# More gathers beside the first dense pass of a graph network, and VectorE's work there in halves and quarters

## The chip, the cores and the metric

One core of a Trainium2 chip runs the kernel. The time is that of the device, in microseconds, of one execution; lower is better. The engines are PE (TensorE), DVE (VectorE), ACT (ScalarE), POOL (GpSimd) and SP (SyncE, which here only issues transfers).

## The reference, cut to what matters

There are 100000 nodes with 64 features and 25000 edges. The node features are normalised, clipped and put through a block that gathers the rows at both ends of each edge, adds the weighted rows up at the other end, and feeds mi, mo and the node's own row to four dense layers. Two graph convolutions follow.

```python
h = jnp.maximum(_layernorm(x, axis=-1), 0.0)
mi = segment_sum(ew * h[start], end, num_segments=n)
mo = segment_sum(ew * h[end], start, num_segments=n)
h = jnp.concatenate([mi, mo, h], axis=1)
for W, b, g, be in layers:                      # four dense layers, 64 wide
    h = jnp.tanh(_layer_norm(h @ W + b, g, be))
x = x + h
h = jnp.maximum(_layernorm(x, axis=-1), 0.0)
x = x + _L1_gnn_ref(h, ...)                     # two convolutions over the same edges
```

## The kernel before, in words

The work runs in stages, each written out per engine; semaphores tie the engines together and each engine works through its own list in order.

**The first dense pass.** The node table lies in 128 partitions with 782 columns of 64 values. It is worked through in `NB` = 25 blocks of 32 columns (128 x 2048 values, 1 MB; the last block has 14 columns). `pre_x` has three buffers. For each block SP loads x (L325); VectorE sums each row (L688), makes the mean (L689) and subtracts it (L691), which is `p_front`; ScalarE squares the block (L1058, `p_squares`); VectorE sums the squares (L696) and makes the inverse standard deviation in eleven small instructions (L699, `newton`), then clips and scales in four quarters of 512 columns (L704), which is `p_back`; PE transposes each quarter (L1250) and multiplies by the own-row part of the first layer's weights (L1256, L1258); ScalarE evicts both (L1050); SP stores the result to `y_tab` (L329). VectorE's order is p_front(m+1), p_back(m), so the sums of block m+2 stand behind the four normalise quarters of block m. SP's order is: wait for all four transposes of block m, load block m+3 into the buffer that they free, wait for the evictions of m, store m.

**The gathers beside it.** An edge group is four columns of 128 edges; each column has two ends, so a group needs eight indirect gathers of 128 rows from x. The gathers go into `area`, which has room for all 49 groups. GpSimd issues them (L537). The gathers of the first `AHEAD` = 25 groups are issued during the dense pass and wait only for the indices; then GpSimd waits for the last store of the pass.

**The edge stage.** For each column GpSimd adds two blocks of 128 rows into `y_tab` by indirect scatters (L543). At every second column it waits for the values of that pair (`a_vals`, from ScalarE) and for all scatters of earlier columns to have landed (`a_scattered`); the rest of the gathers is spread behind the pairs:

```python
if t % 2 == 0:
    waits((S["a_vals"], t // 2 + 1), (S["a_scattered"], 32 * t))
for e in range(2):
    a_scatter(t, e)
...
upto = 2 * GT * AHEAD + (t + 1) * 2 * (ECOL - GT * AHEAD) // (ECOL - 16)
```

VectorE, PE and ScalarE make the values of a group from its gathered rows (`a_group`); ScalarE's buffer holds the values of two groups. The four dense layers start when all scatters have landed.

Of the kernel before, what the change touches and what calls it, by code (L numbers as in the profile page):

```python
# [25 lines left out]
ALU = mybir.AluOpType  # L26
ACT = mybir.ActivationFunctionType
AX = mybir.AxisListType

N, E, D = 100000, 25000, 64  # L30
# [7 lines left out]
GC = 8  # L38
W = GC * D
GT = 4  # L40
EG = ECOL // GT
Q = 4
BW = Q * W
BLK = 32
NB = (NCOL + BLK - 1) // BLK
# [1 line left out]
STREAM = [(NB + 1) // 2, NB // 2]  # L47
TURNS = STREAM[0] + 1
FIRST_SPARE = N + PN
AHEAD = 25  # L50
C_AHEAD = (5, 10)
UC = 16
UW = UC * D
# [11 lines left out]
def wait(eng, sem, value):  # L65

    if isinstance(value, int) and value <= 0:
        return
    eng.wait_ge(sem, value)
# [31 lines left out]
def landed(k, m):  # L101

    return 16 * k + 16 + (16 if isinstance(m, int) and m == NB - 1 else 0)
# [67 lines left out]
def gnn_kernel(nc, x, src, dst, attr, ew, mlp, conv, out, y_tab, x1_tab, agg_tab):  # L171
    ctx = ExitStack()
    with ctx:
        def sb(name, shape, dt=F32):
            return ctx.enter_context(nc.sbuf_tensor(name, shape, dt))

        def sem(name):
            return ctx.enter_context(nc.semaphore(name))
# [72 lines left out]
        for name in ("l_x1", "l_r", "l_a2"):  # L251
# [9 lines left out]
        pre_x = [blk[0], blk[1], e_buf[:, 0:2, :].rearrange("p a w -> p (a w)")]  # L261
        s_t = e_buf[:, 0, 0:8 * P].rearrange("p (h i) -> p h i", h=2)
        a_same = [blk[h][0:P, 0:16 * P].rearrange("p (c i) -> p c i", c=4) for h in range(2)]
        pre_sq = e_buf[:, 2:4, :].rearrange("p a w -> p (a w)")
# [12 lines left out]
        f_stat = sb("f_stat", [128, 7, BLK])  # L277
# [7 lines left out]

        names = """act_step pool_passed w_zero edges_ready pads_zero pads_ready w_ready consts iota_done loads_ends loads_edges loads_g loads_w zero_tile
            agg_clear dve_step
            p_x0 p_x1 p_x2 p_xc p_sq p_ss p_nrm p_xt p_ht p_z p_ze p_stored
            key_ready a_rows0 a_rows1 a_xc a_sq a_hw a_r a_same a_t a_ts a_v a_vals a_sidx a_scattered
            m_x00 m_x01 m_x10 m_x11 m_y0 m_y1 m_z0 m_z1 m_zsq0 m_zsq1 m_zss0 m_zss1  # L290
            m_rstd0 m_rstd1 m_zn0 m_zn1 m_zt0 m_zt1 m_h0 m_h1 m_back0 m_back1 m_out0 m_out1 m_stored0
# [6 lines left out]
        S = {name: sem(name) for name in names}  # L298
# [32 lines left out]
        def b8(ap):  # L331

            return ap.unsqueeze(2).to_broadcast([ap.shape[0], ap.shape[1], D])

        def cols(ap):
            return ap.rearrange("p (c d) -> p c d", d=D)
# [166 lines left out]
        def _(pool):  # L503
# [45 lines left out]
            ahead = [(t, e) for t in range(ECOL) for e in range(2)]  # L549
            for t, e in ahead[:2 * GT * AHEAD]:  # L550
                a_gather(t, e)
            pool.wait_ge(S["p_stored"], landed(NB - 1, NB - 1))
            left = 2 * GT * AHEAD
            for t in range(ECOL):
# [100 lines left out]
        def newton(step, var, y, t):  # L655

            v = nc.vector
            step(v.tensor_scalar(out=y.bitcast(I32), in0=var.bitcast(I32), scalar1=-0.5, scalar2=MAGIC,
                                 op0=ALU.mult, op1=ALU.add))
            for _ in range(3):  # L660
                step(v.scalar_tensor_tensor(out=t, in0=y, scalar=-0.5, in1=y, op0=ALU.mult, op1=ALU.mult))  # L661
                step(v.tensor_tensor(out=t, in0=t, in1=var, op=ALU.mult))  # L662
                step(v.scalar_tensor_tensor(out=y, in0=t, scalar=1.5, in1=y, op0=ALU.add, op1=ALU.mult))
# [7 lines left out]
        def _(dve):  # L671
            v = nc.vector
            step, back = Steps(dve, S["dve_step"]), Steps(dve, S["dve_back"])
# [9 lines left out]
            dve.wait_ge(S["iota_done"], 3)  # L683
            v.tensor_copy(spare[:, :, :], spare_i[:, :, :]).then_inc(S["w_zero"], 1)

            def p_front(m):
                dve.wait_ge(S[f"p_x{m % 3}"], landed(m // 3, m))
                step(v.tensor_reduce(out=f_stat[:, 0, :], in_=cols(pre_x[m % 3]), axis=AX.X, op=ALU.add))  # L688
                step(v.tensor_scalar(out=f_stat[:, 0, :], in0=f_stat[:, 0, :], scalar1=1.0 / D, scalar2=None,  # L689
                                     op0=ALU.mult))  # L690
                v.tensor_tensor(out=cols(pre_x[m % 3]), in0=cols(pre_x[m % 3]), in1=b8(f_stat[:, 0, :]),  # L691
                                op=ALU.subtract).then_inc(S["p_xc"], 1)

            def p_back(m):
                dve.wait_ge(S["p_sq"], m + 1)
                v.tensor_reduce(out=f_stat[:, 2, :], in_=cols(pre_sq), axis=AX.X, op=ALU.add)\  # L696
                    .then_inc(S["p_ss"], 1)
                dve.wait_ge(S["p_ss"], m + 1)
                step(v.tensor_scalar(out=f_stat[:, 3, :], in0=f_stat[:, 2, :], scalar1=1.0 / D, scalar2=EPS,  # L699
                                     op0=ALU.mult, op1=ALU.add))  # L700
                newton(step, f_stat[:, 3, :], f_stat[:, 4, :], f_stat[:, 5, :])
                for q in range(Q):
                    part = cols(pre_x[m % 3][:, q * W:(q + 1) * W])
                    v.scalar_tensor_tensor(out=part, in0=part, scalar=0.0, in1=b8(f_stat[:, 4, q * GC:(q + 1) * GC]),  # L704
                                           op0=ALU.max, op1=ALU.mult).then_inc(S["p_nrm"], 1)

            p_front(0)
            dve.wait_ge(S["loads_w"], 16 * N_LOADS_W)
            step(v.tensor_reduce(out=w_sum[:, :], in_=w_raw[:, :, :], axis=AX.X, op=ALU.add))
            step(v.tensor_scalar(out=w_mean[:, :], in0=w_sum[:, :], scalar1=1.0 / D, scalar2=None, op0=ALU.mult))  # L710
# [14 lines left out]
                                 op0=ALU.mult))  # L725
            for k in (1, 2):
                step(v.scalar_tensor_tensor(out=b_sel[:, k], in0=b_part[:, k], scalar=ident[0:3, k:k + 1],
                                            in1=b_sel[:, k - 1], op0=ALU.mult, op1=ALU.add))
# [3 lines left out]

            for m in range(NB):
                if m + 1 < NB:
                    p_front(m + 1)
                p_back(m)

            dve.wait_ge(S["loads_ends"], 64)
            dve.wait_ge(S["pads_ready"], 3)
# [3 lines left out]
                                   in1=end_f[:, :, FULL], op0=ALU.mult, op1=ALU.add).then_inc(S["edges_ready"], 1)  # L743
# [127 lines left out]
            for i in range(2):  # L871
# [107 lines left out]
                for m in range(NB - 1):  # L979
# [4 lines left out]
                    else:  # L984
# [12 lines left out]
                                op0=ALU.mult).then_inc(S["bn_ready"], 1)  # L997
# [5 lines left out]
                                     op0=ALU.mult))  # L1003
# [3 lines left out]
                                     op0=ALU.max, op1=ALU.add))  # L1007
# [4 lines left out]
                                op=ALU.subtract).then_inc(S["bn_done"], 1)  # L1012
# [7 lines left out]
            for m in range(NB):  # L1020
                dve.wait_ge(S[f"f_in{m % 4}"], 48 * (m // 4 + 1) + (48 if m == NB - 1 else 0))
                v.tensor_tensor(out=cols(l_a2[m % 4]), in0=cols(l_a2[m % 4]),  # L1022
                                in1=bn_s[:, 1, 0, :].unsqueeze(1).to_broadcast([128, BLK, D]),
                                op=ALU.mult).then_inc(S["f_p"], 1)
# [6 lines left out]
        def _(act):  # L1031
            a = nc.scalar
            step = Steps(act, S["act_step"])
# [15 lines left out]
            def copy(o, i_):  # L1049
                return a.activation(o, i_, ACT.Copy)  # L1050

            def group_of(table, n):
                return table[:, :, bass.ds(GT * n, GT)]

            def p_squares(m):
                act.wait_ge(S["p_xc"], m + 1)
                wait(act, S["p_ss"], m)
                a.activation(pre_sq, pre_x[m % 3], ACT.Square).then_inc(S["p_sq"], 1)  # L1058

            def p_evict_t(m, q):  # L1060
# [4 lines left out]
            def p_evict_z(m, q):  # L1065
                act.wait_ge(S["p_z"], Q * m + q + 1)
                wait(act, S["p_stored"], 16 * m)
                copy(pre_z[:, q * W:(q + 1) * W], psum[4 + q][:, :]).then_inc(S["p_ze"], 1)

            p_squares(0)  # L1070
            for m in range(NB):
                if m + 1 < NB:
                    p_squares(m + 1)
                for q in range(Q + 1):
                    if q < Q:
                        p_evict_t(m, q)
                    if q:
                        p_evict_z(m, q - 1)

            act.wait_ge(S["edges_ready"], 1)  # L1080
            act.wait_ge(S["p_ss"], NB)
            copy(e_key[:, 0], group_of(end_f, 0)).then_inc(S["key_ready"], 1)

# [393 lines left out]
```

## Time and profile before

| | before |
|---|---|
| median of 3 runs | 4455.2 us (4453.67 to 4465.34) |
| the profiled execution | 4467.42 us, span 4465.0 us |
| granted TensorE clock, mean | 0.759 of full speed |
| busy: PE, DVE, ACT, POOL | 2963.0, 2876.0, 1505.4, 2839.4 us |
| HBM read and written | 308.52 and 193.83 MB |

Busy time is the sum of the instructions of an engine as the profiler saw them. In rows in order of time the first number is the start in us from the start of the span, the second the length; "x4" says that four instructions in a row were merged; what stands in brackets is the idle time of the engine before the row and what ended it.

### The profile page before, as it was taken

What the parts mean: (1) busy time and instruction counts of PE and PEld (TensorE: products, weight loads), DVE (VectorE), ACT (ScalarE), POOL (GpSimd) and SP (SyncE); (2) the same over time, 40 slices, a digit from 0 to 9 for tenths busy, and PEclk for the clock granted to TensorE, in tenths of its full rate; (3) what the DMA queues carried; (4) which work ended last, traced back from release to release, by engine and by line L of the source; (5) the groups of instructions that cost most, each with busy time, mean ns of one, the idle gap of its engine ahead of it and who ended that gap; (6) DMA issues with size and microseconds to landing.
All of it is one profiled execution on the core that took longest, in us unless ns stands there. A gap on an engine that the chain in (4) does not pass through costs nothing. (4 is left out here: it accounts for less than half of the span.)

```text
span 4465.0 us, 51955 instructions
## 1 busy us (share of the span) xinstructions
PE 2963.0 (66%) x14556; PEld 1983.4 (44%) x14556; DVE 2876.0 (64%) x5759; ACT 1505.4 (34%) x2642; POOL 2839.4 (64%) x3177
## 2 busy tenths in 40 slices
PE   5775444444444888888755555655677777776799
PEld 4553222222224666666544444444644444443533
DVE  8988666666654666667454545544377787777354
ACT  4541111111113666666433333333233343333200
POOL 7757888888874333333278777777777777777000
PEclk9887767776767999989855555555877787777899
DMA  5542222222223543453222222222744444454799
GB/s 169 203 155 18 19 19 19 19 19 19 19 17 117 187 174 129 163 186 134 83 40 35 36 36 35 36 37 36 277 104 118 118 127 116 114 168 128 279 421 385
DMA packets 238863, 503.96 MB, mean 113 GB/s; under 512 B 146192, under 2 KB 146704, under 8 KB 204944
## 3 DMA queue, kind: packets, MB, share of 16 engines
q1 hardware_dynamic: 87400, 438.00, 25.8%
q0 software_dynamic: 150528, 64.35, 15.2%
q8 instruction: 49, 0.80, 0.1%
q14 instruction: 78, 0.64, 0.0%
q10 hardware_dynamic: 808, 0.17, 0.0%
HBM read 308.52 MB, written 193.83 MB: 113 GB/s over the span
## 5 line engine op out<-in xcount | busy, mean ns | idle before, releaser
L627 POOL DMA_INDIRECT agg_tab<-v_buf,to_i x392 | 653.6, 1667 | 211.2 <-issue 147.5
L543 POOL DMA_INDIRECT y_tab<-v_buf,to_i x392 | 637.0, 1625 | 180.8 <-issue 126.5
L1288 PE MATMUL bank<-blk,e_buf 128*64 128x512 f32 x784 | 284.5, 890 | 534.3 <-DVE e_buf L788 534.3
L1050 ACT ACTIVATE v_buf<-bank 128x256 f32<-128x256 f32 (+1 forms) x296 | 134.4, 455 | 1201.7 <-DMA agg_tab<-v_buf,to_i 513.2
L537 POOL DMA_INDIRECT area<-in_x,end_i x392 | 431.8, 1102 | 120.6 <-issue 113.9
L620 POOL DMA_INDIRECT area<-agg_tab,end_i x392 | 421.0, 1074 | 121.5 <-issue 118.4
L620 POOL DMA_INDIRECT area<-x_tab,end_i x392 | 393.9, 1005 | 130.2 <-issue 111.5
L806 DVE TENSOR_REDUCE m_stat<-area 128x8 f32<-128x512 f32 x400 | 266.0, 681 | 296.1 <-ACT area L1118 287.2
L1250 PE MATMUL bank<-ident,area 128*128 128x128 f32 x2000 | 291.8, 298 | 187.2 <-DVE area L813 187.1
L1288 PEld LDWEIGHTS bank<-blk,e_buf 128*64 128x64 f32 x784 | 86.1, 201 | 697.9 <-issue 638.1
L578 POOL TENSOR_SCALAR m_stat<-m_stat 128x32 f32<-128x32 f32 (+1 forms) x400 | 95.8, 240 | 467.8 <-DVE m_stat L806 399.3
L1377 PE MATMUL bank<-ident,e_buf 128*128 128x128 f32 x392 | 101.2, 407 | 393.6 <-DVE e_buf L909 248.8
L1258 PE MATMUL bank<-w_blk,area 128*128 128x128 f32 x2400 | 352.2, 290 | 0.0
L1250 PEld LDWEIGHTS bank<-ident,area 128*128 128x128 f32 x2000 | 246.8, 153 | 222.0 <-DVE area L813 134.8
L1258 PEld LDWEIGHTS bank<-w_blk,area 128*128 128x128 f32 x2400 | 294.7, 193 | 69.3 <-issue 69.3
L1137 ACT ACTIVATE area<-bank,shift,gain 128x512 f32<-128x512 f32 x400 | 290.8, 778 | 92.7 <-PE bank L1250 84.7
L765 DVE TENSOR_TENSOR blk<-bank,e_key 128x2048 f32<-128x2048 f32 x98 | 224.1, 2287 | 60.2 <-PE bank L1238 60.2
L1238 PE MATMUL bank<-ident,e_key 128*128 128x128 f32 x1568 | 254.6, 315 | 7.3 <-DVE bn_s L1011 5.4
L1118 ACT ACTIVATE area<-bank 128x512 f32<-128x512 f32 x300 | 179.2, 597 | 232.9 <-PE bank L1258 232.9
L1238 PEld LDWEIGHTS bank<-ident,e_key 128*128 128x128 f32 x1568 | 239.7, 229 | 37.8 <-issue 31.1
L1377 PEld LDWEIGHTS bank<-ident,e_buf 128*128 128x128 f32 x392 | 64.8, 203 | 419.9 <-DVE e_buf L909 263.4
L1409 PE MATMUL bank<-msg,same 128*128 128x64 f32 x1568 | 238.0, 316 | 0.0
(197 smaller groups left out, 6432.2 us busy)
## 6 DMA issues: line engine op xcount, KB each, us to landing
agg_tab<-wide SPq DMA_DIRECT2D x52, 992.0 KB, 12.0
area<-y_tab SPq DMA_DIRECT2D x48, 1024.0 KB, 7.5
y_tab<-wide SPq DMA_DIRECT2D x24, 1024.0 KB, 4.2
area<-in_x SPq DMA_DIRECT2D x24, 1024.0 KB, 8.2
x_tab<-area SPq DMA_DIRECT2D x24, 1024.0 KB, 4.3
blk<-agg_tab SPq DMA_DIRECT2D x24, 1024.0 KB, 7.3
blk<-x_tab SPq DMA_DIRECT2D x48, 512.0 KB, 3.6
blk<-agg_tab SPq DMA_DIRECT2D x48, 512.0 KB
```

What stands on the lines that cost most here:

```text
L537: g.indirect_dma_start(out=area[0:P, (2 * t + e) * D:(2 * t + e + 1) * D], out_offset=None, in_=x[0:N, :], in_offset=bass.IndirectOffsetOn ...
L543: g.indirect_dma_start(out=y_tab[:, :], out_offset=bass.IndirectOffsetOnAxis(ap=to_i[:, e, t:t + 1], axis=0), in_=vals[:, t // GT % 2, t % ...
L620: g.indirect_dma_start(out=area[0:P, (2 * t + e) * D:(2 * t + e + 1) * D], out_offset=None, in_=(x1_tab if i == 0 else agg_tab[0])[0:N, :] ...
L627: g.indirect_dma_start(out=agg_tab[i][:, :], out_offset=bass.IndirectOffsetOnAxis(ap=to_i[:, 0, t:t + 1], axis=0), in_=vals[:, (i * EG + t ...
L765: v.tensor_tensor(out=a_same[h].rearrange("p (e k) i -> p e k i", e=2), in0=psum[h][0:P, 0:4 * P].unsqueeze(1).unsqueeze(1).to_broadcast([ ...
L806: v.tensor_reduce(out=m_stat[:, u, 0, q * GC:(q + 1) * GC], in_=cols(z_sq[u][:, q * W:(q + 1) * W]), axis=AX.X, op=ALU.add).then_inc(S[f"m ...
L1137: a.activation(h_t[u][:, q * W:(q + 1) * W], psum[4 * u + q][:, :], ACT.Tanh, bias=shift[:, l:l + 1], scale=gain[:, l:l + 1]).then_inc(S[f ...
L1238: return t_.matmul(bank[0:P, at_c:at_c + P], e_key[:, b, e, k:k + 1].to_broadcast([P, P]), idp, start=True, stop=True)
L1250: last = t_.transpose(bank[:, a * 128:(a + 1) * 128], source[:, q * W + a * 128:q * W + (a + 1) * 128], ident[:, :])
L1258: last = t_.matmul(bank[:, a * 128:(a + 1) * 128], source[:, q * W + a * 128:q * W + (a + 1) * 128], w_blk[:, l, :], start=False, stop=(a ...
L1288: last = t_.matmul(psum[2 + h][e * D:(e + 1) * D, 0:4 * P], hw[:, b, 2 * h + k, 1 - e, :], a_same[h][:, 2 * e + k, :], start=k == 0, stop= ...
L1409: last = t_.matmul(psum[6][0:P, k * D:(k + 1) * D], same[:, b, k // 2 * 2 + j, k % 2 * P:(k % 2 + 1) * P], msg[:, b, k // 2 * 2 + j, :], s ...
```

## The change

31 instead of 25 groups are gathered ahead. VectorE's work in the dense pass is cut: the sums of x into quarters, one behind each normalise quarter of two blocks before; centre and the sums of squares into halves that alternate. So an instruction with one input from SBUF (a sum) stands between any two large ones with two inputs (centre, normalise). ScalarE's waits count halves instead of wholes.

```diff
-AHEAD = 25
+AHEAD = 31
...
-            def p_front(m):
-                dve.wait_ge(S[f"p_x{m % 3}"], landed(m // 3, m))
-                step(v.tensor_reduce(out=f_stat[:, 0, :], in_=cols(pre_x[m % 3]), axis=AX.X, op=ALU.add))
-                step(v.tensor_scalar(out=f_stat[:, 0, :], in0=f_stat[:, 0, :], scalar1=1.0 / D, scalar2=None,
+            def x_sums(m, q):
+                if q == 0:
+                    dve.wait_ge(S[f"p_x{m % 3}"], landed(m // 3, m))
+                v.tensor_reduce(out=f_stat[:, 0, q * GC:(q + 1) * GC], in_=cols(pre_x[m % 3][:, q * W:(q + 1) * W]),
+                                axis=AX.X, op=ALU.add).then_inc(S["p_sum"], 1)
+
+            def x_means(m):
+                dve.wait_ge(S["p_sum"], Q * (m + 1))
+                step(v.tensor_scalar(out=f_stat[:, 1, :], in0=f_stat[:, 0, :], scalar1=1.0 / D, scalar2=None,
                                      op0=ALU.mult))
...
+            def centre(m, h):
+                part = cols(pre_x[m % 3][:, h * 2 * W:(h + 1) * 2 * W])
+                v.tensor_tensor(out=part, in0=part, in1=b8(f_stat[:, 1, h * 2 * GC:(h + 1) * 2 * GC]),
                                 op=ALU.subtract).then_inc(S["p_xc"], 1)
...
+            def square_sums(m, h):
                 dve.wait_ge(S["p_sq"], m + 1)
+                v.tensor_reduce(out=f_stat[:, 2, h * 2 * GC:(h + 1) * 2 * GC],
+                                in_=cols(pre_sq[:, h * 2 * W:(h + 1) * 2 * W]), axis=AX.X, op=ALU.add)\
                     .then_inc(S["p_ss"], 1)
...
-            p_front(0)
+            for q in range(Q):
+                x_sums(0, q)
+            x_means(0)
+            for h in range(2):
+                centre(0, h)
+            for q in range(Q):
+                x_sums(1, q)
             dve.wait_ge(S["loads_w"], 16 * N_LOADS_W)
...
             for m in range(NB):
                 if m + 1 < NB:
-                    p_front(m + 1)
-                p_back(m)
+                    x_means(m + 1)
+                for h in range(2):
+                    if m + 1 < NB:
+                        centre(m + 1, h)
+                    square_sums(m, h)
+                inv_stds(m)
+                for q in range(Q):
+                    normalise(m, q)
+                    if m + 2 < NB:
+                        x_sums(m + 2, q)
...
             def p_squares(m):
-                act.wait_ge(S["p_xc"], m + 1)
-                wait(act, S["p_ss"], m)
+                act.wait_ge(S["p_xc"], 2 * (m + 1))
+                wait(act, S["p_ss"], 2 * m)
```

`inv_stds` and `normalise` hold the lines L699 to L705 of `p_back` as they were.

## Rows read from the trace of the kernel before

**Rows 1.** The page: busy time, share of the span and instructions of each engine.

```profile
PE 2963.0 (66%) x14556; PEld 1983.4 (44%) x14556; DVE 2876.0 (64%) x5759; ACT 1505.4 (34%) x2642; POOL 2839.4 (64%) x3177
```

**Rows 2.** Busy us by stretch, count in brackets; last PE clock, DMA share, GB/s.

```profile
153.00:177.00 24.00, 18.16 (x104) 13.72 (x104) 23.04 (x39) 12.84 (x18) 18.91 (x17) 0.86 0.57 195
318.00:348.00 30.00, 15.79 (x95) 10.54 (x95) 17.51 (x45) 6.22 (x14) 0.00 (x0) 0.83 0.17 61
400.00:600.00 200.00, 98.00 (x482) 54.60 (x480) 144.45 (x389) 25.36 (x59) 164.65 (x117) 0.69 0.27 19
```

**Rows 3.** VectorE in order of time, one block of the dense pass.

```profile
152.65 2.54 DVE L704 SCALAR_TENSOR_TENSOR blk<-blk,f_stat 128x512 f32<-128x512 f32 x4
155.11 2.27 DVE L688 TENSOR_REDUCE f_stat<-blk 128x32 f32<-128x2048 f32 x1
157.63 2.29 DVE L691 TENSOR_TENSOR blk<-blk,f_stat 128x2048 f32<-128x2048 f32 x1
159.84 2.28 DVE L696 TENSOR_REDUCE f_stat<-e_buf 128x32 f32<-128x2048 f32 x1
...
164.62 2.53 DVE L704 SCALAR_TENSOR_TENSOR e_buf<-e_buf,f_stat 128x512 f32<-128x512 f32 x4
```

**Rows 4.** GpSimd in order of time: the first gather, and three beside that block.

```profile
4.43 1.17 POOL L537 DMA_INDIRECT area<-in_x,end_i  x1 [1.27 <-DMA end_i<-in_src]
...
158.21 2.53 POOL L537 DMA_INDIRECT area<-in_x,end_i  x1 [0.30 <-issue]
161.05 0.94 POOL L537 DMA_INDIRECT area<-in_x,end_i  x1 [0.30 <-issue]
...
164.81 1.31 POOL L537 DMA_INDIRECT area<-in_x,end_i  x1 [0.31 <-issue]
```

**Rows 5.** Gathers of 35 to 301 us: count, busy us, mean ns, idle before.

```profile
L537 POOL DMA_INDIRECT area<-in_x,end_i x179 | 212.3, 1186 | 54.7 <-issue 54.7
```

**Rows 6.** GpSimd by line, 380 to 1298 us, columns as before.

```profile
L543 POOL DMA_INDIRECT y_tab<-v_buf,to_i x348 | 566.8, 1629 | 106.0 <-issue 106.0
L537 POOL DMA_INDIRECT area<-in_x,end_i x186 | 189.4, 1018 | 56.7 <-issue 51.5 <-DMA y_tab<-v_buf,to_i 5.2
```

**Rows 7.** GpSimd in order of time: first scatters of four pairs.

```profile
348.39 1.64 POOL L543 DMA_INDIRECT y_tab<-v_buf,to_i  x1 [46.80 <-ACT v_buf L1050]
...
1286.81 1.91 POOL L543 DMA_INDIRECT y_tab<-v_buf,to_i  x1 [0.30 <-issue]
...
1298.48 1.62 POOL L543 DMA_INDIRECT y_tab<-v_buf,to_i  x1 [0.30 <-issue]
...
1308.60 1.55 POOL L543 DMA_INDIRECT y_tab<-v_buf,to_i  x1 [2.40 <-issue]
```

**Rows 8.** GpSimd's scatters by line, 1305 us to the last one.

```profile
L543 POOL DMA_INDIRECT y_tab<-v_buf,to_i x29 | 45.3, 1564 | 23.7 <-issue 16.2 <-ACT v_buf L1050 4.9 <-DMA y_tab<-v_buf,to_i 2.5
```

**Rows 9.** VectorE's waits, 500 to 1280 us: total us, times, longest.

```profile
DVE tiny L779 <- ACT e_buf L1087: 158.5, 37, 6.5
```

**Rows 10.** VectorE in order of time, before the loop over the blocks.

```profile
15.07 0.49 DVE L709 TENSOR_REDUCE w_sum<-w_raw 128x5 f32<-128x320 f32 x1 [2.12 <-DMA w_raw<-in_L_gnn_W]
...
23.48 2.26 DVE L688 TENSOR_REDUCE f_stat<-blk 128x32 f32<-128x2048 f32 x1
```

**Rows 11.** The block buffers' transfers in the dense pass, issue to landing.

```profile
DMA to landing us min/median/max: 3.1/4.9/7.5
```

**Rows 12.** SP's queue in order of time: loads of x.

```profile
2.74 0.80 SPq L325 DMA_DIRECT2D blk<-in_x  x2
...
160.95 0.33 SPq L325 DMA_DIRECT2D blk<-in_x  x1
...
170.49 0.33 SPq L325 DMA_DIRECT2D e_buf<-in_x  x1
```

**Rows 13.** PE in order of time: transposes of two quarters of that block.

```profile
153.39 1.97 PE L1250 MATMUL bank<-ident,blk 128*128 128x128 f32 x8 [4.03 <-DVE blk L704]
```

**Rows 14.** VectorE in order of time, the end of the dense pass.

```profile
329.42 1.71 DVE L747 MEMSET wide<- 128x1984 f32 x1 [10.70 <-DMA y_tab<-wide]
```

More of the change, by code:

```diff
@@ L287, in gnn_kernel @@
             agg_clear dve_step
-            p_x0 p_x1 p_x2 p_xc p_sq p_ss p_nrm p_xt p_ht p_z p_ze p_stored
+            p_x0 p_x1 p_x2 p_sum p_xc p_sq p_ss p_nrm p_xt p_ht p_z p_ze p_stored
             key_ready a_rows0 a_rows1 a_xc a_sq a_hw a_r a_same a_t a_ts a_v a_vals a_sidx a_scattered
@@ L684, in _, with inv_stds @@
             v.tensor_copy(spare[:, :, :], spare_i[:, :, :]).then_inc(S["w_zero"], 1)
-            def p_front(m):
-                dve.wait_ge(S[f"p_x{m % 3}"], landed(m // 3, m))
-                step(v.tensor_reduce(out=f_stat[:, 0, :], in_=cols(pre_x[m % 3]), axis=AX.X, op=ALU.add))
-                step(v.tensor_scalar(out=f_stat[:, 0, :], in0=f_stat[:, 0, :], scalar1=1.0 / D, scalar2=None,
+            def x_sums(m, q):
[6 more added lines that the diff above has]
+                step(v.tensor_scalar(out=f_stat[:, 1, :], in0=f_stat[:, 0, :], scalar1=1.0 / D, scalar2=None,
                                      op0=ALU.mult))
-                v.tensor_tensor(out=cols(pre_x[m % 3]), in0=cols(pre_x[m % 3]), in1=b8(f_stat[:, 0, :]),
+            def centre(m, h):
+                part = cols(pre_x[m % 3][:, h * 2 * W:(h + 1) * 2 * W])
+                v.tensor_tensor(out=part, in0=part, in1=b8(f_stat[:, 1, h * 2 * GC:(h + 1) * 2 * GC]),
                                 op=ALU.subtract).then_inc(S["p_xc"], 1)
-            def p_back(m):
+            def square_sums(m, h):
                 dve.wait_ge(S["p_sq"], m + 1)
-                v.tensor_reduce(out=f_stat[:, 2, :], in_=cols(pre_sq), axis=AX.X, op=ALU.add)\
+                v.tensor_reduce(out=f_stat[:, 2, h * 2 * GC:(h + 1) * 2 * GC],
+                                in_=cols(pre_sq[:, h * 2 * W:(h + 1) * 2 * W]), axis=AX.X, op=ALU.add)\
                     .then_inc(S["p_ss"], 1)
-                dve.wait_ge(S["p_ss"], m + 1)
+            def inv_stds(m):
+                dve.wait_ge(S["p_ss"], 2 * (m + 1))
                 step(v.tensor_scalar(out=f_stat[:, 3, :], in0=f_stat[:, 2, :], scalar1=1.0 / D, scalar2=EPS,
@@ L701, in p_back, with normalise @@
                 newton(step, f_stat[:, 3, :], f_stat[:, 4, :], f_stat[:, 5, :])
[L702 to L705, printed above, removed]
-            p_front(0)
+            def normalise(m, q):
+                part = cols(pre_x[m % 3][:, q * W:(q + 1) * W])
+                v.scalar_tensor_tensor(out=part, in0=part, scalar=0.0, in1=b8(f_stat[:, 4, q * GC:(q + 1) * GC]),
+                                       op0=ALU.max, op1=ALU.mult).then_inc(S["p_nrm"], 1)
+            for q in range(Q):
[5 more added lines that the diff above has]
+                x_sums(1, q)
             dve.wait_ge(S["loads_w"], 16 * N_LOADS_W)
@@ L1080, in _ @@
             act.wait_ge(S["edges_ready"], 1)
-            act.wait_ge(S["p_ss"], NB)
+            act.wait_ge(S["p_ss"], 2 * NB)
             copy(e_key[:, 0], group_of(end_f, 0)).then_inc(S["key_ready"], 1)
```

## The prediction, made before the change was run

> **What bounds the kernel now.** I read the page first: over the whole span no engine is full; PE, VectorE and GpSimd are each busy about two thirds of it [rows 1]. Such a mean says nothing about a change in one stage, so I took the busy time by stretches next. It shows two stages with different limits [rows 2]. In a 24 us stretch of the first dense pass VectorE is busy 23.04 us; GpSimd runs 17 instructions there. In the edge stage behind it (400 to 600 us) VectorE has 144 of 200 us, GpSimd 165 us, and GpSimd adds 0.30 us between any two of its DMAs, 117 times: it has no free time. So the dense pass is VectorE's and the edge stage is GpSimd's. The change lengthens the one and takes work from the other, and the sum is the difference.
>
> The dense pass in order of time: one block of 32 columns is normalise (4 quarters), sum of x, mean, centre, sum of squares, ten small instructions, and the next normalise begins 164.62 - 152.65 = 11.97 us later [rows 3]. VectorE waits for nothing between. Beside it GpSimd gathers. An undisturbed gather takes 0.94 us and 0.30 us to the next; one that begins 0.58 us into the 2.29 us centre takes 2.53 us, and one that begins inside the first normalise quarter takes 1.31 us [rows 4]. So a gather is held until the VectorE instruction with two SBUF inputs is over. Long sums with one input hold nothing. The mean gather is 1.186 us + 0.305 us of gap = 1.49 us [rows 5] where 1.25 would be possible.
>
> The edge stage: GpSimd issues four scatters per pair of columns and then two or three gathers (192 gathers over 90 pairs; then 8 pairs with none). A scatter is 1.629 + 0.305 = 1.93 us, a gather 1.018 + 0.305 = 1.32 us [rows 6], so a pair with two gathers is 4 x 1.93 + 2 x 1.32 = 10.4 us and one with three 11.7 us (the row: 1286.81 to 1298.48). 78 x 10.38 + 12 x 11.70 = 950 us, which is 348.39 to 1298.48 [rows 7]. In the last pairs, without gathers, the period is still some 9.5 us ((45.3 + 23.7) x 4 / 29), because 2.4 us of waiting stands where gathers stood [rows 7, 8]. That is the heart of the forecast: **a gather in a pair is partly free, since it fills a wait for the last scatter to land.**
>
> **What the change gives in the edge stage.** 48 gathers move ahead. 144 are left for the 90 pairs, by the formula 1.6 per pair: 54 pairs with two and 36 with one. Twelve pairs go from three to two: 12 x 1.32 = 15.8 us, certain while two gathers still outlast the wait (2 x 1.32 = 2.65 us against 2.4). 36 pairs go from two to one: bounds are 0 and 1.32 us each. With one gather the pair is four scatters (7.73 us, their last gap of 0.30 us taken out) and some 2.45 us until the landing: 9.88 us, a gain of 0.50. I take this, as the tail shows the wait directly: 36 x 0.50 = 18.0 us. Together **-33.8 us**; bounds 15.8 and 63.3 us. VectorE can supply the faster pace: it waits 158.5 us over 37 groups there, 4.3 us in a group of 20.8 [rows 9], and the new group takes about 20.
>
> **What it costs in the dense pass.** Per block VectorE gets five more large instructions: x sums four instead of one, centre and square sums two each. What a cut costs is seen in normalise: four quarters of 512 span 2.54 us where one instruction of 2048 takes 2.29 us [rows 3]. That is 0.08 us per cut; from start to start (2.46 for four, 2.21 for one) the same. I take 0.07, since one completion wait behind the sum is also saved: 5 x 0.07 = 0.35 us, 24 blocks: **+8.4 us**, the period 12.32 us. Bounds: nothing, and the 0.16 us that these two durations give as an instruction's fixed part, (4 x 0.69 - 2.29) / 3, which is 5 x 0.16 x 24 = 19 us.
>
> Ahead of the loop something is saved. VectorE ends centre 0 at 12.95 us and idles to 15.07 for the weights [rows 10]. The x sums of block 1, which cost 2.3 us at 23.48, now stand in that gap. They need 2.5 us and push the weights by 0.6 us, so the mean of block 1 starts about 1.6 us sooner: **-1.6 us**. Block 1 must have landed by 13.2 us: issued by 3.5 [rows 12], the slowest landing 7.5 us [rows 11], so it has.
>
> The new order also has a **wait that was not there**. x sums of block m+2 now stand behind the first normalise quarter of block m, 1.85 us earlier than the sum stood; queued behind them on VectorE are the other three quarters, for which the transposes wait. The block's load is issued by SP when the transposes of block m-1 are over. In every other block the load goes out late, since PE and ScalarE are slower through it: normalise at 152.65, load at 160.95, 8.30 us on; in the block after it 5.87 us (164.62 to 170.49) [rows 3, 12]. Landing takes 4.9 us in the median [rows 11], so a late one lands 13.2 us behind its normalise; the sum stood at 11.97 + 2.46 = 14.43 us and was never late. Now quarter 1 ends 0.6 us later, which holds the second set of transposes (eight took 1.97 us from 153.39 [rows 13]) by about 0.3 us: the landing is at 13.5 us, the need at 12.32 + 0.60 = 12.92. That is 0.58 us in 12 of 24 blocks, **+7.0 us**; bounds 0 (all loads early) and 14 us (all late). The blocks that go out early land at some 11.4 us and cost nothing.
>
> So the pass: 8.4 + 7.0 - 1.6 = **+13.8 us**, and the first scatter, which came 19 us behind the last store (329.42 to 348.39 [rows 7, 14]), moves to about 362 us.
>
> **Are 248 gathers over by then?** The first starts at 4.4 us [rows 4]; undisturbed they end at 4.4 + 248 x 1.25 = 314 us; at today's 1.49 us at 374. Today a chance start is held for (2.2 x 2.2 / 2 + 4 x 0.6 x 0.6 / 2) / 11.97 = 0.26 us in the mean, and 0.24 was seen (1.49 - 1.25). With halves of 1.14 us it is (2 x 0.65 + 4 x 0.18) / 12.6 = 0.16 us, so 1.41 each and an end at 354 us: some 8 us to spare. GpSimd has 47 us of idle time ahead of the first scatter today [rows 2, 7], which covers this move; if that cover were gone, each 1 us late would be 1 us lost.
>
> **The sum.** -33.8 + 13.8 = -20.0 us. The profiled execution took 4467.42 us, 2.4 us more than its span, so it would be 4447; the median of the runs is 4455.2, 0.27% below the profiled one, and I set the same difference against it: 4435 us. What comes behind the edge stage waits for its last scatter and moves as a whole.
>
> **The rivals.**
> (a) The forecast, its own range 4427 to 4441 (the load wait between 0 and 14 us). Chance 0.55.
> (b) One-gather pairs wait for nothing and take 9.06 us: -63.3 + 13.8 gives 4406. The tail's 9.5 us with no gather speaks against it. 0.05.
> (c) The shorter instructions don't ease the gathers, they stay at 1.49 us and end at 374, 11 to 12 us behind the need: 4446. For it: what GpSimd needs within a gather shows only by its delays. Against it: the normalise quarter cost a gather only 0.37 us. This is also the case that the change does not do what it says. 0.12.
> (d) One-gather pairs stay at 10.4 us, because the landing takes longer or another engine sets the pace: -15.8 + 13.8 gives 4453. VectorE's 4.3 us of waiting per group speaks against it. 0.10.
> (f) The other side: the loads become the pass's bound. If they land in 7.5 us, as the slowest did, late blocks wait 8.3 + 0.3 + 7.5 - 12.92 = 3.2 us and early ones 1.1 us, 51 us in all: 4455.2 - 33.8 + 51 + 6.8 = 4479. It makes the kernel measurably slower from 1.7 us of waiting per block on. For it: the wait stands at the head of VectorE's queue. Against it: that 7.5 us belongs to the start, and the median is 4.9. 0.10.
>
> About 0.3% (13 us) is what a measurement of this kernel can tell from no change. Faster by more: (a), (b) and half of (e), less a little for (a)'s end: 0.63. Within: (c), (d) and the rest: 0.27. Slower: (f), 0.10. The range reaches from a little below (a) to (d), 4419 to 4455; outside are (b), (f) and little else.
>
> **What would show it.** In the profile after: blocks 12.3 and 12.9 us long in turn, and VectorE's first x sum waiting for a load in every other one; no gather of 2.5 us, few over 2.1; the first scatter near 362 us with GpSimd idle ahead of it; 90 pairs at 10.4 and 9.9 us; the last scatter about 20 us sooner. I am wrong if the blocks are over 14 us, if the last early gather ends behind the first values, or if one-gather pairs are not shorter.

## The result, and the profile after

The changed kernel takes 4448.32 us (median of 20 runs, 4435.03 to 4461.46), the kernel before 4462.38 us in the runs beside it (4442.38 to 4474.84): a ratio of 0.997, 95% interval 0.9959 to 0.9982. It is faster by 14 us, 0.3%; forecast were 20 us off 4455.2, 0.45%. The direction was right, the size was not. The new profiled span is 4448.3 us, 16.7 us under the old one. By stretches of the two profiled executions, in us:

| stretch | before | after | difference | forecast |
|---|---|---|---|---|
| span start to first normalise | 32.98 | 30.78 | -2.2 | -1.6 |
| first to last normalise | 282.5 | 312.1 | +29.6 | +15.4 |
| last normalise to first scatter | 32.9 | 37.4 | +4.5 | 0 |
| first to last scatter | 1023.4 | 984.9 | -38.5 | -33.8 |
| behind the last scatter | 3093.2 | 3083.2 | -10.0 | 0 |

The edge stage gave what was expected and a little more. The dense pass took back 31.9 us where 13.8 were expected, and in it the loop over the blocks is the line that missed. Lines of the changed kernel stand higher than before: x sums L689, centre L699, square sums L704, normalise L716, transposes L1276, weights L1284. VectorE's waits up to 345 us (total us, times, longest):

```profile
DVE f_stat L689 <- DMA blk<-in_x: 16.9, 13, 4.5
DVE f_stat L689 <- DMA e_buf<-in_x: 6.0, 6, 1.3
```

One wait of 4.5 us is that for the first load of all, as before; the other 18 make 18.4 us, where the forecast had 12 waits and 7.0 us. This is one block on VectorE in order of time (the small instructions left out), and behind it SP's loads of x and, over the whole pass, the time from their issue to their landing:

```profile
162.47 0.71 DVE L716 SCALAR_TENSOR_TENSOR blk<-blk,f_stat 128x512 f32<-128x512 f32 x1
164.35 0.69 DVE L689 TENSOR_REDUCE f_stat<-blk 128x8 f32<-128x512 f32 x1 [1.17 <-DMA blk<-in_x]
164.96 0.72 DVE L716 SCALAR_TENSOR_TENSOR blk<-blk,f_stat 128x512 f32<-128x512 f32 x1
...
167.40 0.67 DVE L716 SCALAR_TENSOR_TENSOR blk<-blk,f_stat 128x512 f32<-128x512 f32 x1
...
168.92 1.23 DVE L699 TENSOR_TENSOR blk<-blk,f_stat 128x1024 f32<-128x1024 f32 x1
170.06 1.21 DVE L704 TENSOR_REDUCE f_stat<-e_buf 128x16 f32<-128x1024 f32 x1
...
176.04 0.71 DVE L716 SCALAR_TENSOR_TENSOR e_buf<-e_buf,f_stat 128x512 f32<-128x512 f32 x1
177.90 0.69 DVE L689 TENSOR_REDUCE f_stat<-blk 128x8 f32<-128x512 f32 x1 [1.15 <-DMA blk<-in_x]
```

```profile
159.40 0.33 SPq L325 DMA_DIRECT2D blk<-in_x  x1
...
173.05 0.33 SPq L325 DMA_DIRECT2D blk<-in_x  x1
```

```profile
DMA to landing us min/median/max: 3.0/4.8/7.3
```

The block is 176.04 - 162.47 = 13.57 us long, against 11.97 [rows 3]. Two blocks in a row wait, by nearly the same amount. The load goes out 173.05 - 162.47 = 10.6 us behind its block's first normalise; before it was 8.3 or 5.9 in turn [rows 3, 12]. Its landing has not changed [rows 11]. PE in order of time shows why it goes out so late:

```profile
163.24 0.66 PE L1276 MATMUL bank<-ident,blk 128*128 128x128 f32 x4 [1.06 <-DVE blk L716]
165.74 1.11 PE L1276 MATMUL bank<-ident,blk 128*128 128x128 f32 x4 [1.84 <-DVE blk L716]
...
167.32 2.08 PE L1284 MATMUL bank<-w_blk,v_buf 128*128 128x128 f32 x8
169.19 1.06 PE L1276 MATMUL bank<-ident,blk 128*128 128x128 f32 x4
...
172.42 0.60 PE L1276 MATMUL bank<-ident,blk 128*128 128x128 f32 x4
...
174.67 1.16 PE L1284 MATMUL bank<-w_blk,v_buf 128*128 128x128 f32 x8
```

The second quarter's transposes wait 1.84 us for VectorE, which waits for its load with quarters 2 to 4 queued behind. Behind that pause PE's instructions run at the lower of its two speeds for a while: four transposes take 1.06 to 1.11 us, later 0.60, and eight matmuls 2.08, later 1.16. The load goes out when the fourth quarter's transposes are over (172.42 + 0.60). The windows (same columns as [rows 2]) say the same of the whole stretch, 0.74 against 0.86 in the clock column; the edge stage, 400 to 600 us, has fewer DMAs on GpSimd, 109 for 117:

```profile
153.00:177.00 24.00, 20.13 (x99) 15.15 (x99) 21.62 (x45) 10.97 (x17) 15.70 (x15) 0.74 0.43 151
400.00:600.00 200.00, 106.69 (x527) 59.79 (x528) 152.93 (x416) 27.74 (x64) 159.91 (x109) 0.70 0.24 18
```

What PE's clock is worth in this can be read from three blocks in a row of the same pass. These are their windows (same columns), their first x sums, and the loads that go out in the first two:

```profile
70.04:83.59 13.55, 10.93 (x52) 8.22 (x52) 12.00 (x25) 6.33 (x10) 10.81 (x10) 0.75 0.50 178
83.59:97.15 13.56, 9.37 (x52) 7.04 (x52) 11.98 (x25) 7.83 (x11) 10.82 (x10) 0.87 0.60 218
97.15:109.57 12.42, 10.43 (x52) 7.62 (x52) 11.94 (x24) 5.85 (x10) 9.68 (x10) 0.73 0.51 174
```

```profile
71.83 0.69 DVE L689 TENSOR_REDUCE f_stat<-e_buf 128x8 f32<-128x512 f32 x1 [1.07 <-DMA e_buf<-in_x]
...
85.40 0.69 DVE L689 TENSOR_REDUCE f_stat<-blk 128x8 f32<-128x512 f32 x1 [1.10 <-DMA blk<-in_x]
...
97.79 0.67 DVE L689 TENSOR_REDUCE f_stat<-blk 128x8 f32<-128x512 f32 x1
```

```profile
80.66 0.33 SPq L325 DMA_DIRECT2D blk<-in_x  x1
...
92.67 0.33 SPq L325 DMA_DIRECT2D blk<-in_x  x1
```

The first two blocks wait for the same time. At a granted clock of 0.75 the load goes out 80.66 - 70.04 = 10.62 us behind the first normalise, at 0.87 it goes out 92.67 - 83.59 = 9.08 us behind it, and then the next block does not wait at all. The same comes once more in this pass, from 203.13 to 216.69 us.

GpSimd, first by line (33 to 318 us; count, busy us, mean ns, idle), then in order of time: two gathers that begin inside a centre half (at 157.63 and at 171.19), the last early gather with the first scatter, and a pair with two gathers followed by one with one:

```profile
L537 POOL DMA_INDIRECT area<-in_x,end_i x195 | 221.4, 1135 | 63.4 <-issue 63.4
```

```profile
157.71 1.96 POOL L537 DMA_INDIRECT area<-in_x,end_i  x1 [0.31 <-issue]
...
171.46 1.76 POOL L537 DMA_INDIRECT area<-in_x,end_i  x1 [0.30 <-issue]
...
360.92 0.94 POOL L537 DMA_INDIRECT area<-in_x,end_i  x1 [0.30 <-issue]
380.27 1.64 POOL L543 DMA_INDIRECT y_tab<-v_buf,to_i  x1 [18.41 <-ACT v_buf L1076]
...
1252.25 1.57 POOL L543 DMA_INDIRECT y_tab<-v_buf,to_i  x1 [1.17 <-ACT v_buf L1076]
...
1262.57 1.62 POOL L543 DMA_INDIRECT y_tab<-v_buf,to_i  x1 [0.30 <-issue]
...
1270.10 1.02 POOL L537 DMA_INDIRECT area<-in_x,end_i  x1 [0.30 <-issue]
1272.15 1.57 POOL L543 DMA_INDIRECT y_tab<-v_buf,to_i  x1 [1.03 <-ACT v_buf L1076]
```

The longest gather beside the pass is 1.96 us instead of 2.84, the early gathers take 1.44 us each and end at 361.9. The first scatter then waits 18.4 us for its values: it is late with the pass, by 31.9 us against [rows 7]. The pair with two gathers takes 10.32 us, that with one 9.58; over all of them the means are 10.37 (54 pairs) and 9.79 (36 pairs). The rows put the wait behind a pair with one gather down to ScalarE's values, but by the semaphores these were there 8.8 us or more earlier in all 36 cases; what came last was the landing of the pair's last scatter, 0.76 to 0.86 us before the next scatter in 35 of them.

At the end of the pass the clearing of the buffer (one row, VectorE; before in [rows 14]) comes 17.2 us behind the last normalise (342.87); before it was 13.9 behind (315.49):

```profile
360.02 1.71 DVE L773 MEMSET wide<- 128x1984 f32 x1 [13.74 <-DMA area<-in_x,end_i]
```

### The profile page after: what moved, and what is told of

Read it like the earlier page. It is cut to its first block and busy times, and to the rows that moved or that the text cites. A ratio compares the mean times of both kernels' runs of the same rounds, so it can differ in the third digit from the quotient of the medians.

```text
span 4448.3 us, 52080 instructions
## 1 busy us (share of the span) xinstructions
PE 3014.3 (68%) x14556; PEld 2007.4 (45%) x14556; DVE 2883.2 (65%) x5884; ACT 1505.7 (34%) x2642; POOL 2825.2 (64%) x3177
## 3 DMA queue, kind: packets, MB, share of 16 engines
q0 software_dynamic: 150528, 64.35, 13.5%
## 5 line engine op out<-in xcount | busy, mean ns | idle before, releaser
L1276 PE MATMUL bank<-ident,area 128*128 128x128 f32 x2000 | 291.2, 297 | 187.8 <-DVE area L839 187.6
L1284 PE MATMUL bank<-w_blk,area 128*128 128x128 f32 x2400 | 348.7, 288 | 0.0
L1276 PEld LDWEIGHTS bank<-ident,area 128*128 128x128 f32 x2000 | 246.2, 153 | 222.5 <-DVE area L839 135.1
L1284 PEld LDWEIGHTS bank<-w_blk,area 128*128 128x128 f32 x2400 | 291.6, 192 | 68.8 <-issue 68.8
L921 DVE TENSOR_TENSOR same<-bank,e_key 128x1024 f32<-128x1024 f32 x98 | 119.7, 1221 | 196.6 <-PE bank L1435 187.4
```

The costliest lines, as they stand in the source:

```text
L1276: last = t_.transpose(bank[:, a * 128:(a + 1) * 128], source[:, q * W + a * 128:q * W + (a + 1) * 128], ident[:, :])
L1284: last = t_.matmul(bank[:, a * 128:(a + 1) * 128], source[:, q * W + a * 128:q * W + (a + 1) * 128], w_blk[:, l, :], start=False, stop=(a ...
```

## The experiments

The theory was that the place of the x sums is what costs: at the head of VectorE's queue behind one normalise quarter, a wait for a load holds the other three quarters, with them the transposes, and with them the next load. Against it stood that the cuts themselves, the more frequent gathers, or loads that land late anyway make the pass longer. Each ratio is to the kernel before on the same chip, with its 95% interval.

**One part alone (e1, e2).** The first takes only the new count of groups, the second only the cuts.

```diff
 # e1: the kernel before
-AHEAD = 25
+AHEAD = 31
 # e2: the changed kernel
-AHEAD = 31
+AHEAD = 25
```

> The kernel before with 31 groups gathered ahead and VectorE uncut. Theory A (the cuts cost the pass about 28 us and the early gathers give the edge stage about 38 us, each independent of the other): the dense pass is as before, the last normalise near 315 us; 200 gathers are done by 302 us and the other 48 follow at 1.25 to 1.35 us each, so they end near 363 us, some 15 us behind the moment at which the first values are there; the edge stage takes 985 us instead of 1023; net -23 us, ratio 0.995. Rival B (the cuts are what lets the gathers be done in time, and the gain is lost without them): first scatter at 375 us or later and the kernel within 0.2% of before.

> The changed kernel with 25 groups gathered ahead: only VectorE's cuts. Theory A: the first scatter comes 28 to 32 us later than before, the edge stage is as before (1023 us), net +28 to +32 us, ratio 1.0065. Rival (the cuts cost what the prediction said, the rest of the long pass in the profile is one execution's): +14 us, ratio 1.003.

Measured: the count alone 4438.3 us, ratio 0.9948 (0.9935 to 0.9961); the cuts alone 4495.44, ratio 1.0067 (1.0051 to 1.0082). With the count alone the loop takes 282.9 us and no load is waited for but the first. The gathers are then too late by a little: the first scatter follows the last early gather at once, 18.7 us later than before.

```profile
365.82 0.94 POOL L537 DMA_INDIRECT area<-in_x,end_i  x1 [0.30 <-issue]
367.07 1.64 POOL L543 DMA_INDIRECT y_tab<-v_buf,to_i  x1 [0.30 <-issue]
```

With the cuts alone the loop takes 316.9 us and VectorE's waits up to 345 us are all there, with 48 gathers fewer beside the pass:

```profile
DVE f_stat L689 <- DMA blk<-in_x: 20.6, 15, 4.7
DVE f_stat L689 <- DMA e_buf<-in_x: 8.5, 7, 1.3
```

So the added gathers do not make the loads late; the new work on VectorE does. The gain of the change comes from one number, AHEAD, and the cuts as they stand take part of it back. (The edge stage, with the gathers of before, took 1024.1 us, as before: 1023.4.)

**The sums back behind the quarters (e3).** All cuts stay, but the four x sums stand behind the four normalise quarters.

```diff
                 for q in range(Q):
                     normalise(m, q)
+                for q in range(Q):
                     if m + 2 < NB:
                         x_sums(m + 2, q)
```

> The changed kernel with the four sums of x of block m+2 behind all four normalise quarters instead of between them; as many instructions, the first sum 1.8 us later. Theory A (the long blocks come from the wait for the load at the first sum): no or hardly any waits for loads, blocks of 12.4 us, the last normalise near 327 us, edge stage 985 us, net -22 us, ratio 0.995. Rival C (PE and ScalarE set the pace of the pass once their clock is lower): blocks stay at 13 us or more, waits turn up elsewhere, ratio 0.997 as with the change.

Measured: 4429.04 us, ratio 0.9921 (0.9908 to 0.9934). Only the first load is waited for, these blocks are 166.73 - 154.41 = 12.32 us long, the loop 291.3 us. Waits, and VectorE in order of time:

```profile
DVE f_stat L689 <- DMA blk<-in_x: 4.5, 1, 4.5
```

```profile
154.41 2.56 DVE L716 SCALAR_TENSOR_TENSOR blk<-blk,f_stat 128x512 f32<-128x512 f32 x4
156.89 2.45 DVE L689 TENSOR_REDUCE f_stat<-blk 128x8 f32<-128x512 f32 x4
...
166.73 2.58 DVE L716 SCALAR_TENSOR_TENSOR e_buf<-e_buf,f_stat 128x512 f32<-128x512 f32 x4
```

One order of the same instructions is worth 21 us in the loop. The five cuts cost 12.34 - 11.97 = 0.37 us a block in the mean, 0.07 each.
**A fourth buffer (e4).** The changed kernel, in its own order, with a fourth block buffer in the part of `area` that the last four groups fill later, and each load issued a block earlier.

```diff
-        pre_x = [blk[0], blk[1], e_buf[:, 0:2, :].rearrange("p a w -> p (a w)")]
+        pre_x = [blk[0], blk[1], e_buf[:, 0:2, :].rearrange("p a w -> p (a w)"),
+                 area[:, (EG - 4) * W:EG * W]]
...
-                if m + 3 < NB:
+                if m + 4 < NB:
                     sp.wait_ge(S["p_xt"], Q * (m + 1))
-                    load_block(sp, pre_x[m % 3], x, m + 3, S[f"p_x{m % 3}"])
+                    load_block(sp, pre_x[m % 4], x, m + 4, S[f"p_x{m % 4}"])
```

> The changed kernel with a fourth block buffer (in the part of the gather area that is filled last), so that a block is loaded one block earlier; nothing else differs. Theory A: VectorE never waits for a load after the first, blocks of 12.3 to 12.5 us in spite of the sums between the normalise quarters, the last normalise near 327 us, first scatter near 362, edge stage 985 us, net -25 us, ratio 0.9945. Rival C: blocks stay at 13 us or more because PE's part is as slow as before, ratio 0.997.

Measured: 4437.11 us, ratio 0.9937 (0.9921 to 0.9954). No wait but the first, blocks of 12.42 us, loop 293.1 us.

```profile
DVE f_stat L690 <- DMA blk<-in_x: 4.7, 1, 4.7
```

So the 1.1 us by which the changed kernel's blocks are longer is the wait, and not what the order does to VectorE's instructions themselves. (The index of the buffer counts to four instead of three wherever it stands; those lines are left out.) This run also shows when loads go out in this order where nothing waits: 7.94 to 9.5 us behind the block's first normalise, 8.6 in the mean. The early blocks of before, at 5.9, are gone, but not by the order alone: in e3, with the sums behind the quarters, they go out at 7.14 to 8.93 us, 8.0 in the mean, and in e1, with VectorE's order as it was, at 7.1 to 8.8 from 150 us on. Against e3 the order costs 0.6 us.

**Fewer cuts, and the other half of them (e6, e7).** e6 is e3 with the x sum whole; e7 is the changed kernel with centre and square sums whole and the quarter sums left between the normalise quarters.

```diff
 # e6, from e3
-                for q in range(Q):
-                    if m + 2 < NB:
-                        x_sums(m + 2, q)
+                if m + 2 < NB:
+                    x_sums(m + 2)
 # e7, from the changed kernel
-                for h in range(2):
-                    if m + 1 < NB:
-                        centre(m + 1, h)
-                    square_sums(m, h)
+                if m + 1 < NB:
+                    centre(m + 1)
+                square_sums(m)
```

> The changed kernel with the sums of x in one instruction behind the four normalise quarters; centre and square sums stay in halves. Theory A: only two more large instructions per block than before at 0.07 to 0.1 us each, blocks of 12.1 us, no waits for loads, last normalise near 317 us; the longest hold of a gather is still one half (about 1.1 us), 1.40 us per gather, end near 352 us, just at the first scatter; edge stage 985 us; net -34 us, ratio 0.992. Rival B (it is the quarter sums between two-input instructions that ease the gathers): 1.45 us or more per gather, they end at 362 us or later, net -24 us, ratio 0.9945.

> The changed kernel with centre and square sums whole again; only the sums of x in quarters between the normalise quarters. Theory A (it is the place of the first sum, at the head of VectorE's queue in front of three normalise quarters, that makes the load late for the next block): waits for loads in most blocks, about 1 us each, blocks of 13 us and more, last normalise near 335 us, ratio 0.996 to 0.998. Rival C (the wait comes from the longer block with all cuts together): hardly any waits, blocks of 12.2 us, ratio 0.993.

Measured: halves only 4428.52 us, ratio 0.9914 (0.9895 to 0.9933), blocks of 12.12 us; quarter sums only 4461.78, ratio 0.9992 (0.9981 to 1.0002), most blocks 13.5 to 13.8 us long, with the waits in full. That is no measurable gain, and worse than expected: the last normalise comes at 347 us, not 335. VectorE's waits up to 345 us:

```profile
DVE f_stat L689 <- DMA blk<-in_x: 21.3, 15, 4.9
DVE f_stat L689 <- DMA e_buf<-in_x: 8.8, 7, 1.5
```

The harmful part is the quarter sums between the quarters. What eases the gathers is the halves: an early gather costs 1.36 us with them alone, 1.50 with the quarter sums alone, 1.49 before, 1.44 in the change.

**Fewer groups without cuts (e5).** The kernel before with AHEAD = 29, so that the gathers are over in time.

```diff
-AHEAD = 25
+AHEAD = 29
```

> The kernel before with 29 groups gathered ahead, VectorE uncut. Theory A (early gathers cost nothing as long as they end before the first values are there): 200 gathers by 302 us, 32 more at about 1.3 us end near 344 us, in front of the first scatter, which stays near 349 us; 160 gathers are left, so 70 pairs with two and 20 with one, edge stage 996 us instead of 1023; net -27 us, ratio 0.994, as good as 31 groups uncut or a little better. Rival B (only 31 groups with their many one-gather pairs bring the gain, and the end of the early gathers does not matter): 2 to 8 us slower than 31 groups uncut.

Measured: 4434.55 us, ratio 0.9931 (0.9912 to 0.9951). The early gathers end at 346.1, the first scatter comes at 353.8, the stage takes 993.7 us. One number, and no cut, gives more than the whole change.

**The change again (e8).** The changed kernel once more, for a second profile.

> The changed kernel once more. If the load wait belongs to the order of the instructions, this execution shows it as the first profile did: 16 or more waits, the last normalise 26 us or more later than before. If the first profile was an accident of PE's clock, about 12 waits and a pass about 14 us longer.

Measured: 4460.87 us in one run, span 4458.2. Here 21 waits behind the first take 25 us, the loop 318.0, the first scatter comes at 386.66. The waits vary from execution to execution of the same kernel, between 18 and 25 us in two profiles, and the blocks without one are 12.4 us in both.

**One quarter later, and one group more (e10, e9).** e10 is the changed kernel with each x sum one normalise quarter later, e9 is e6 with AHEAD = 32.

```diff
 # e10
-                for q in range(Q):
-                    normalise(m, q)
-                    if m + 2 < NB:
-                        x_sums(m + 2, q)
+                for q in range(Q + 1):
+                    if q < Q:
+                        normalise(m, q)
+                    if q and m + 2 < NB:
+                        x_sums(m + 2, q - 1)
 # e9
-AHEAD = 31
+AHEAD = 32
```

> The kernel of e6 (centring and squares in halves, one whole x sum behind the four normalise quarters, 31 groups ahead) with 32 groups ahead. In e6 the early gathers ended at 340.7 us and the first scatter came at 352.7, some 12 us later, so eight more gathers at 1.36 us each (10.9 us) still fit. Theory (the gathers beside the pass are free as long as they end before the first scatter): the pass stays at blocks of 12.1 us and the first scatter at some 353; the two pairs of one group move eight gathers out of the edge stage, as a lone gather costs there (9.8 us for four pairs of one gather turned into none, at 9.5, or of two into one, at 0.6 each): the stage goes from 986.7 to some 982 to 985, the time to a ratio of 0.990 to 0.991. Rival: the pairs of the edge stage are by now set by something else than gathers (those without a gather take 9.5 us, those with one 9.8), and the last group gains under 2 us: 0.991 to 0.992, no difference to e6.

> The changed kernel with one edit: each quarter of the next-but-one block's x sum stands one normalise quarter later (n0, n1, x0, n2, x1, n3, x2, x3 instead of n0, x0, n1, x1, n2, x2, n3, x3). All cuts stay, and so does the turn of one-input and two-input instructions but for the last two. Theory A (the load wait feeds itself, as the first sum stands ahead of three of the four normalise quarters of its block, whose transposes free the buffer of the next load): the sum is needed some 0.7 us later, and only two quarters stand behind it; waits of 0 to 0.5 us a block, blocks of 12.4 to 12.8 us, loop 296 to 300 us, first scatter at some 362 to 366 us, ratio 0.993 to 0.995. Rival (the wait is a load that lands late for another reason, such as the gathers' traffic): the waits shrink by the 0.7 us alone and stay near 0.3 to 0.5 us in all of the blocks. Rival 2 (the fall of the wait does nothing for the time, as in the whole changed kernel another thing sets it): ratio 0.997 as the change itself.

Measured, e10: 4430.54 us, ratio 0.993 (0.9916 to 0.9943). Four waits behind the first are left, 3.0 us in all; the loop takes 293.1 us, a little under the range named, and the other blocks 12.26 us. VectorE's waits up to 345 us, and one of the four in order of time:

```profile
DVE f_stat L689 <- DMA blk<-in_x: 6.1, 2, 4.8
DVE f_stat L689 <- DMA e_buf<-in_x: 1.7, 3, 0.7
```

```profile
166.85 1.32 DVE L716 SCALAR_TENSOR_TENSOR e_buf<-e_buf,f_stat 128x512 f32<-128x512 f32 x2
169.52 0.69 DVE L689 TENSOR_REDUCE f_stat<-blk 128x8 f32<-128x512 f32 x1 [1.35 <-DMA blk<-in_x]
```

This longest one had its load issued at 161.76, only 7.2 us behind a first normalise, and 7.8 us until the sum ran: a slow landing. The next block is 12.26 us long again. A wait that isn't followed by another is cheap, and the edit took away most of 18 to 25 us. It changes two things at once, which this run doesn't part: the sum is needed some 0.6 us later, and the loads go out at 5.9 to 9.0 us behind the first normalise instead of 8.5 to 10.6, with two quarters ahead of the wait and a higher clock of PE (0.80 over the loop against 0.76).

Measured, e9: 4422.21 us, ratio 0.9914 (0.99 to 0.9928). The stage shrank to 982.5 us, from 986.7, and the first scatter came as early as in e6 (352.45). The ratio is that of e6: one group more can't be told from none. Both are faster than the kernel before and than the change; their intervals and that of AHEAD = 29 alone overlap.

## Why the prediction was right or wrong

**The edge stage, right.** Forecast -33.8 us, found -38.5 in the profile and -33.5 in the second one (989.9). Pairs with one gather take 9.79 us in the mean (forecast 9.88), with two 10.37 (10.38): the second gather of a pair costs 0.58 us instead of 1.32, as it takes the place of the wait for a landing. The rivals (b) and (d) fall.

**The gathers, nearly right.** Forecast 1.41 us each and an end at 354; found 1.44 and 361.9, 1.41 and 354.5 in the second profile. The cuts had a small part in it: without any (e1) they end at 366.8. They were over well ahead of the first values, so rival (c) falls. That the first scatter came later hid a part of it: with the count alone, where it could have come earlier, the gathers set it (367).

**The cuts, nearly right.** Forecast 0.35 us a block; 0.37 in e3, 0.15 for two cuts in e6, 0.45 in the changed order (e4). Rival (e) falls. The 0.08 between e3 and e4 lies in the four normalise quarters, with a mean of 724 ns in e4 and 698 in e3.

**The load wait, the step that failed.** "That is 0.58 us in 12 of 24 blocks, +7.0 us; bounds 0 (all loads early) and 14 us (all late). The blocks that go out early land at some 11.4 us and cost nothing." It was 18.4 us in 18 blocks, 25 in 21 of the second profile, outside its bounds. The blocks were 13.2 to 13.7 us long in 17 of 23 cases, not 12.3 and 12.9 in turn; the sign named for being wrong, over 14 us, was set too far out to show it. (The 11.4 us is by its own terms 5.87 + 0.3 + 4.9 = 11.1, and rival (f) 47 us for 51; nothing hangs on that.) Two things were wrong in it.

First, no load goes out early any more. The step took over from the trace before that every other one does, and counted only the first quarter's delay (0.3 us). But the early loads belonged to blocks in which PE had its full clock (windows of the two blocks of [rows 3, 12], same columns):

```profile
152.65:164.62 11.97, 10.33 (x52) 7.87 (x52) 11.49 (x20) 4.93 (x9) 9.53 (x8) 0.72 0.40 122
164.62:176.58 11.96, 7.82 (x52) 5.86 (x52) 11.48 (x19) 7.91 (x10) 9.43 (x8) 1.00 0.74 267
```

In the changed kernel, from the second block on, none that issues a load is granted more than 0.87. With a sum behind each quarter the fourth quarter begins 3 x 0.6 = 1.8 us later, and PE has to pause between quarters. Where nothing waits, the load goes out at 7.9 to 9.5 us (e4), not at 5.9 or 8.6. As e3 and e1 show, the order is only a part of that; what else took the full clock away there isn't shown.

Second, a wait doesn't repay itself. In an order where only VectorE's later work is behind the wait, a wait of w lengthens the block by w and gives the next load w more time. Here three quarters and their transposes are behind it, so the next load goes out w later too, and the next block waits again. PE's slow stretch behind the pause makes it worse: of the 10.5 us at which loads go out, 1.1 are the wait, and the remaining 9.4 are the late end of e4's 7.9 to 9.5. That gives 9.4 + 4.8 (landing) = 14.2 us against a need at 12.42 + 0.64 = 13.06 us behind the normalise: 1.1 to 1.2 us, which is what the rows show, block after block. Moved by one quarter (e10), the sum has 0.6 us more, the loads go out earlier, and the chain doesn't start. The clock has its part in the chain: in the two blocks at 0.87 the load went out 1.5 us earlier behind the same wait, and the chain broke. So in this pass the wait renewed itself only while PE was slow. Whether the wait slows PE or PE's slowness makes the wait the runs don't part; without a wait (e4) the clock over the loop is 0.78, with it 0.76.

Rival (f), the loads as the pass's bound, was right in the place ("the wait stands at the head of VectorE's queue") and wrong in the reason: the loads don't land later (median 4.8 us), they go out later. It was priced at 51 us and given 0.10.

**The end of the pass, not foreseen.** From the last normalise to the first scatter there are 4.5 us more (e8: 37.5 us, the same); 3.2 of them lie ahead of the clearing of the buffer. With neither the wait nor the order (e6) it is 35.4. But it isn't owed to the cuts: 29 groups without a cut (e5) have 37.8. PE's last matmul of the pass ends 12.7 us behind the last normalise, at a granted clock of 0.86 from 335.54 to 360.02 us; before it was 10.2 us, at 1.00 from 308.30 to 329.42. Why the clock differs there isn't shown.

**Behind the last scatter.** 10.0 us less in the profile, in work that the change doesn't touch. The four dense layers take 850.2 to 858.0 us in the ten profiles of experiments, 857.1 before and 852.7 after; this is a difference between executions, and it hides or adds what a change of 0.3% gives. So the 14 us of the medians can't be divided up to the last few us. That they came as near to the 20 forecast as they did is in part luck: with the pass as it was found, the forecast's sum would be -33.8 + 31.9 = -1.9 us. What filled it up in the profile were the 4.7 us more of the edge stage and these 10.0.

## What to carry to other kernels

When work is moved ahead in a queue, price not only the wait that it may meet but what stands behind it: if the next transfer hangs on that, the wait can renew itself block after block, and a buffer's slack doesn't grow back. Take an earlier use of a buffer together with an earlier load (a further buffer), or leave the use a little later (here by one quarter). And try each half of such a change alone: here a smaller count of groups without cuts, or the count with halves and the sum where it was, gained two to three times what the whole did (0.7 and 0.9% against 0.3%).

## What was not expected of the hardware

Instructions of one engine in a row paid about 0.075 us per cut, (12.34 - 11.97) / 5 and (12.12 - 11.97) / 2, whether the pieces were of 512 or of 1024 columns. The clock granted to PE changed with what VectorE did, with the same matmuls to do: over the loop it is 0.86 before and 0.83 with more groups alone (e1, e5), 0.82 with halves (e6), 0.79 and 0.78 with all cuts and no wait (e3, e4), and 0.76 in the runs with the load wait (the change, e2, e7, e8). And halving the two-input instructions eased the gathers more in one order than in another: in the change 44 gathers began inside a centre half and took 1.72 us in the mean, with halves alone (e6) only 23 did, one in a block instead of two, at 1.82 us. That makes most of the step from 1.36 to 1.44 us; the rest is that the gathers which began in a normalise quarter took 1.10 us in the change and 0.94 in e6. Why the gathers fall differently in each order was not followed.
